# Attention maxima from the high halves in row groups, three heads a launch

**Profiler page.** The page is one execution under the profiler, slowest core; times in us unless marked ns, Lnnn a source line. Parts: engine busy times, 40 slices in busy tenths (PEclk is TensorE's granted clock), DMA queues, the critical chain, the costliest instruction groups (busy, mean ns, idle before and its releaser), DMA issues.

```text
span 2643.6 us, 40723 instructions
## 1 busy us (share of the span) xinstructions
PE 2420.4 (92%) x11856; PEld 820.3 (31%) x11856; DVE 1816.3 (69%) x2799; ACT 1536.3 (58%) x2657; POOL 1872.3 (71%) x563
## 2 busy tenths in 40 slices
PE   5788999899998999999899998999999899999997
PEld 3222323233332332323233332332323233232222
DVE  4887766666766776666676666776666676767664
ACT  2255565565565665665565565665655565566674
POOL 4176876877867877876877867877876877868600
PEclk7899999999999999999999999999999999999999
DMA  3210111111110121111011110021111111110001
GB/s 70 74 41 21 45 41 44 29 25 58 41 57 23 29 62 27 57 41 45 29 25 57 41 58 24 26 65 25 58 41 43 31 25 57 25 57 1 33 1 48
DMA packets 65806, 105.35 MB, mean 40 GB/s; under 512 B 23856, under 2 KB 24624, under 8 KB 65584
## 3 DMA queue, kind: packets, MB, share of 16 engines
q1 hardware_dynamic: 65584, 102.57, 13.7%
HBM read 35.14 MB, written 16.78 MB: 20 GB/s over the span
## 4 chain that ended last, share of the span: by engine, by line
PE 66%; issue 10%; POOL 10%; DVE 7%; ACT 6%; SPq 1%; DMA 0%; POOLq 0%; ACTq 0%; DVEq 0%
PE aux_ps L755 26%; PE pv L755 14%; PE scores_q L755 14%; PE scores_t L755 12%; POOL exp_sum L337 7%; DVE maxima L615 5%; ACT expo L541 3%; POOL pair_sum L323 1%; POOL z_lo L432 1%; ACT pair_sum L478 1%; ACT L578 1%; ACT L546 1%; SPq L358 1%; DVE k_lo L609 0%; ACT aux_ps L481 0%
## 5 line engine op out<-in xcount | busy, mean ns | idle before, releaser
L615 DVE TENSOR_REDUCE maxima<-scores_q 128x1 f32<-128x512 f32 x2010 | 1328.0, 686 | 525.6 <-PE scores_q L755 519.2
L541 ACT ACTIVATE expo<-scores_t 128x512 f32<-128x512 f32 x2048 | 1110.7, 596 | 764.3 <-PE scores_t L755 730.3
L337 POOL TENSOR_TENSOR exp_sum<-exp_sum,expo 128x2048 f32<-128x2048 f32 x300 | 1358.3, 4528 | 56.8 <-ACT expo L541 37.0
L755 PE MATMUL scores_q<-k_stack,q_stack 96*128 96x512 f16 x2010 | 779.0, 388 | 52.3 <-DVE maxima L615 38.0
L755 PE MATMUL scores_t<-q_stack,k_stack 97*128 97x512 f16 x2048 | 700.6, 384 | 37.5 <-ACT expo L541 34.4
L337 POOL TENSOR_TENSOR exp_sum<-expo 128x2048 f32<-128x2048 f32 x60 | 271.9, 4531 | 507.6 <-ACT expo L541 507.6
L755 PE MATMUL pv<-expo,v_tok 128*32 128x512 f32 x4096 | 561.2, 621 | 0.0
L755 PEld LDWEIGHTS scores_q<-k_stack,q_stack 96*128 96x128 f16 x2010 | 195.3, 97 | 776.3 <-DVE maxima L615 467.0
L755 PEld LDWEIGHTS scores_t<-q_stack,k_stack 97*128 97x128 f16 x2048 | 199.8, 99 | 304.9 <-ACT expo L541 108.3
L755 PE MATMUL aux_ps<-pair_sum,mean_ones 128*128 128x512 f32 x256 | 152.9, 685 | 101.7 <-POOL pair_sum L323 101.7
L755 PEld LDWEIGHTS pv<-expo,v_tok 128*32 128x32 f32 x4096 | 81.5, 109 | 241.1 <-issue 213.5
(11 more groups left out here) (91 smaller groups left out, 1965.8 us busy)
## 6 DMA issues: line engine op xcount, KB each, us to landing
x<-in_x_dram SPq DMA_DIRECT2D x16, 1024.0 KB, 4.9
q_stack<-q_hi SPq DMA_DIRECT2D x256, 64.0 KB, 2.0
k_stack<-k_hi SPq DMA_DIRECT2D x256, 64.0 KB, 2.0
y<-in_x_dram SPq DMA_DIRECT2D x16, 1024.0 KB, 5.0
out_dram<-y SPq DMA_DIRECT2D x32, 512.0 KB, 2.8
k_stack<-k_lo SPq DMA_DIRECT2D x128, 64.0 KB, 2.0
q_stack<-q_lo SPq DMA_DIRECT2D x128, 64.0 KB, 2.0
expo<-in_L_conv_W_dram SPq DMA_DIRECT2D x2, 256.0 KB, 4.0
```

Source lines behind the costliest of these rows:

```text
L337: add(exp_sum[:], first, expo[:, t % RING], ALU.add).then_inc(tiles_added, 1)
L541: nc.scalar.activation(expo[:, s % RING, j, :], scores_t[:, (COL_TILES * s + j) % BANKS_T, :], ACT.Exp, scale=SCALE).then_inc(exp_ready, 1)
L615: nc.vector.tensor_reduce(maxima[:, i // HALVES, i % HALVES:i % HALVES + 1], max_bank(n, i)[0], AX.X, ALU.max).then_inc(max_ready, 1)
L755: return nc.tensor.matmul(dst, lhs, rhs, start=start, stop=stop, skip_group_check=True)
```

**Old kernel.**

- median of three runs: 2649.45 us (2646.18 to 2659.08)
- profiled execution: 2645.46 us, span 2643.6 us
- TensorE (PE) busy: 2420.4 us, 92% of the span
- GpSimd (POOL) busy: 1872.3 us, 71%
- VectorE (DVE) busy: 1816.3 us, 69%
- ScalarE (ACT) busy: 1536.3 us, 58%
- mean granted TensorE clock: 0.961

**Task.**

```python
x_tok = jnp.transpose(x.reshape(B, C, H * W), (0, 2, 1))
res = layernorm(x_tok, norm_w, norm_b)
q = jnp.einsum('bsc,hcd->bshd', res, Q_W) + Q_b      # 8 heads of 32
k = jnp.einsum('bsc,hcd->bshd', res, K_W) + K_b
v = jnp.einsum('bsc,hcd->bshd', res, V_W) + V_b
qk = jnp.einsum('bshd,bthd->bhst', q, k) * scale
attn = jax.nn.softmax(qk, axis=-1)
o = jnp.einsum('bhst,bthd->bshd', attn, v)
o = jnp.einsum('bshd,hdc->bsc', o, O_W) + O_b
o = o + x_tok
m = layernorm(o, ln2_w, ln2_b)
m = jax.nn.gelu(m @ W1.T + b1, approximate=False) @ W2.T + b2
out = m + o
```

**Modification.** The maxima are taken from the product of the high halves alone, with a contraction over 32 partitions: the four heads of a group lie in the four row groups of the array, and a launch makes three such matmuls into three PSUM banks, which one reduction reads. Per image there are 43 launches (22 and 21 in the two halves of a step), 1 or 2 a slot. The next launch waits for the reduction before it. The exponentials' scores have two banks instead of three. The stacks are no longer needed for the maxima, so there is one copy of each, and the split parts have two copies. TensorE's order in a slot is written out anew, some auxiliary products are cut in two around a score, some tasks move by a slot, and GpSimd's pair sums stand ahead of its tile sum.

```diff
-BANKS_T = 3
+BANKS_T = 2
+BANKS_Q = 3
...
-    0: ["V0", "V1"], 1: ["SUM3", "NM1"], 2: ["V2"], 3: ["V3"], 4: ["MEAN1_0", "MEAN1_1"], 5: ["O0"], 6: ["O1"],
-    8: ["VAR1_0", "VAR1_1"], 9: ["SUM0"], 10: ["O2"], 11: ["O3"], 12: ["QK0"], 13: ["QK1"], 14: ["MEAN2_0", "MEAN2_1"],
-    15: ["QK2"], 16: ["NM0", "QK3"], 17: ["SUM1"], 18: ["QK4"], 19: ["VAR2_0", "VAR2_1"], 20: ["QK5"], 21: ["W1_0"],
...
+    0: ["V0"], 1: ["SUM3", "NM1"], 2: ["V1"], 3: ["V2"], 4: ["MEAN1_0", "MEAN1_1"], 5: ["O0"], 6: ["O1"], 7: ["V3"],
+    8: ["VAR1_0"], 9: ["SUM0", "VAR1_1"], 10: ["O2"], 11: ["O3"], 12: ["QK0"], 13: ["QK1"], 14: ["QK2"],
+    15: ["MEAN2_0", "MEAN2_1"], 16: ["NM0", "QK3"], 17: ["SUM1"], 18: ["QK4"], 19: ["VAR2_0", "VAR2_1"], 20: ["QK5"],
...
-SQUARES = {4: [(1, 0)], 5: [(1, 1)], 15: [(2, 0), (2, 1)]}
-PAIR_SUMS = {0: [("mean", 1, 0), ("mean", 1, 1)], 5: [("square", 1, 0)], 6: [("square", 1, 1)], 7: [("mean", 2, 0)],
-             12: [("mean", 2, 1)], 16: [("square", 2, 0), ("square", 2, 1)]}
-NORMALISE = {8: [(1, 0), (1, 1)], 19: [(2, 0), (2, 1)]}
+SQUARES = {5: [(1, 0)], 6: [(1, 1)], 16: [(2, 0), (2, 1)]}
+PAIR_SUMS = {0: [("mean", 1, 0), ("mean", 1, 1)], 6: [("square", 1, 0)], 7: [("square", 1, 1)], 8: [("mean", 2, 0)],
+             13: [("mean", 2, 1)], 17: [("square", 2, 0), ("square", 2, 1)]}
+NORMALISE = {9: [(1, 0)], 10: [(1, 1)], 20: [(2, 0), (2, 1)]}
...
             def take_max(n, i):
-                dve.wait_ge(scores_q_ready, A_UNITS * n + i + 1)
-                nc.vector.tensor_reduce(maxima[:, i // HALVES, i % HALVES:i % HALVES + 1], max_bank(n, i)[0],
-                                        AX.X, ALU.max).then_inc(max_ready, 1)
+                of = units(i)
+                dve.wait_ge(scores_q_ready, LAUNCHES * n + i + 1)
+                nc.vector.tensor_reduce(maxima[:, of[0]:of[-1] + 1], scores_q[:, 0:len(of), :], AX.X, ALU.max
+                                        ).then_inc(max_ready, 1)
...
             def scores_for_max(n, par, i):
...
-                at_least(pe, max_ready, A_UNITS // GROUPS * (GROUPS * n) + i + 1 - ring)
-                mm(bank, q_stack[par][0:STACK, h, t * P:(t + 1) * P], k_stack[par][0:STACK, h, half[kh]], True, True
-                   ).then_inc(scores_q_ready, 1)
...
+                g = unit_of_max(units(i)[-1])[0]
+                pe.wait_ge(hi_ready, 8 * n + 4 * (g + 1))
+                at_least(pe, max_ready, LAUNCHES * n + i)
+                for bank, u in enumerate(units(i)):
+                    g, j, t, kh = unit_of_max(u)
+                    last = mm(scores_q[:, bank, :], parts[par][0][0][cols[j], g, t * P:(t + 1) * P],
+                              parts[par][1][0][cols[j], g, half[kh]], True, True)
+                last.then_inc(scores_q_ready, 1)
...
                 for s in range(SLOTS):
-                    if 1 <= s % KT < POOL_TILES and has(b, "attend") and has(b, "next"):
-                        add_tile(pool, nc.gpsimd.tensor_tensor, b, unit_of(s), s % KT)
                     for kind, which, h in PAIR_SUMS.get(s, []):
...
+                    if 1 <= s % KT < POOL_TILES and has(b, "attend") and has(b, "next"):
+                        add_tile(pool, nc.gpsimd.tensor_tensor, b, unit_of(s), s % KT)
...
+                    for j in (0, 1):
+                        if has(b, "attend"):
+                            scores_for_exp(b, s, j)
+                    for n, i in launches[:1]:
+                        scores_for_max(n, n % 2 if isinstance(n, int) else 1 - par, i)
+                    late_times_v(b, par, s)
+                    for task in names[:sums]:
+                        aux_task(task, b, image_of(task, b))
+                    if has(b, "attend"):
+                        scores_for_exp(b, s, 2)
+                    next(split, None)
+                    if has(b, "attend"):
+                        scores_for_exp(b, s, 3)
+                    next(split, None)
+                    for task in names[sums + 1:]:
+                        aux_task(task, b, image_of(task, b))
+                    for n, i in launches[1:]:
+                        scores_for_max(n, n % 2 if isinstance(n, int) else 1 - par, i)
```

More of the change, by code:

```diff
@@ L57 @@
 FIRST_SCHEDULE = {
-    0: ["V0", "V1"], 2: ["V2"], 3: ["V3"], 4: ["MEAN1_0", "MEAN1_1"], 8: ["VAR1_0", "VAR1_1"], 9: ["SUM0"], 11: ["QK0"],
-    12: ["NM1", "QK1"], 14: ["QK2"], 15: ["QK3"], 17: ["SUM1"], 18: ["QK4"], 19: ["QK5"], 23: ["NM0"], 24: ["QK6"],
-    25: ["SUM2"], 26: ["QK7"],
+    0: ["V0", "V1"], 2: ["V2"], 3: ["V3"], 4: ["MEAN1_0", "MEAN1_1"], 8: ["VAR1_0"], 9: ["SUM0", "VAR1_1"],
+    12: ["NM1", "QK0"], 13: ["QK1"], 14: ["QK2"], 15: ["QK3"], 17: ["SUM1"], 18: ["QK4"], 19: ["QK5"], 23: ["NM0"],
+    24: ["QK6"], 25: ["SUM2"], 26: ["QK7"],
 }
-FIRST_JOINS = {12: 1, 23: 0}
+FIRST_JOINS = {11: 1, 22: 0}
 LAYERNORM_PART = {1: "ln1", 2: "mlp"}
@@ L65 @@
 PROLOGUE = LN1 + [f"V{i}" for i in range(4)] + LN1 + ["NM0"]
-PROLOGUE_LAG = 2
-PROLOGUE_AT = {0: ["MEAN1_0", "MEAN1_1"], 14: ["VAR1_0", "VAR1_1"], **{24 + 5 * i: [f"QK{i}"] for i in range(8)}}
+PROLOGUE_AT = {0: ["MEAN1_0", "MEAN1_1"], 5: ["VAR1_0", "VAR1_1"],
+               **{i: [f"QK{n}"] for n, i in enumerate((8, 10, 12, 14, 16, 17, 18, 19))}}
 def at_least(eng, sem, value):
@@ L89, in build @@
     A_UNITS = HEADS * KT * HALVES
-    A_PER_SLOT = A_UNITS // SLOTS
+    LAUNCHES = -(-A_UNITS // BANKS_Q)
+    LAUNCHES_0 = -(-A_UNITS // (GROUPS * BANKS_Q))
     STACK = 3 * D
@@ L93, in build @@
     STACK_DMAS = 6 * COL_TILES
-    assert A_PER_SLOT == COL_TILES and D * COL_TILES == P and STACK == 96 and KB == GROUPS == HALVES == 2 and KT == 8
+    assert BANKS_Q < COL_TILES and D * COL_TILES == P and STACK == 96 and KB == GROUPS == HALVES == 2 and KT == 8
     def unit_of(s):
@@ L124, in tasks, with slot_launches @@
         return [t for s in range(SLOTS) for t in slot_tasks(b, s)]
-    def slot_maxima(b, s):
+    def slot_launches(b, s):
         if not has(b, "next"):
@@ L130, in slot_maxima @@
         if is_first(b):
[L131 to L134, removed]
+            per_slot = (2 * LAUNCHES - LAUNCHES_0) // SLOTS
+            return [divmod(LAUNCHES_0 + per_slot * s + i, LAUNCHES) for i in range(per_slot)]
+        half_step = SLOTS // 2
+        first, count = (0, LAUNCHES_0) if s < half_step else (LAUNCHES_0, LAUNCHES - LAUNCHES_0)
+        at = s % half_step
+        return [(b + 1, i) for i in range(first + count * at // half_step, first + count * (at + 1) // half_step)]
     FULL = len(tasks(1))
@@ L172, in build @@
         scores_t = psum("scores_t", [P, BANKS_T, HALF])
-        scores_q = psum("scores_q", [P, 2, HALF])
+        scores_q = psum("scores_q", [P, BANKS_Q, HALF])
         pv = psum("pv", [P, HALF])
@@ L196, in build @@
         log_var = pair_sum
-        parts = [[sb(f"{n}_{p}", [P, KB, T], F16) for p in ("hi", "lo")] for n in ("q", "k")]
-        q_stack = [sb(f"q_stack{i}", [P, HEADS, T], F16) for i in range(2)]
-        k_stack = [sb(f"k_stack{i}", [P, HEADS, T], F16) for i in range(2)]
+        parts = [[[sb(f"{n}_{p}{i}", [P, KB, T], F16) for p in ("hi", "lo")] for n in ("q", "k")] for i in range(2)]
+        q_stack = sb("q_stack", [P, HEADS, T], F16)
+        k_stack = sb("k_stack", [P, HEADS, T], F16)
         squares = {1: z2, 2: hidden}
@@ L205, in build @@
         attended = sb("attended", [P, GROUPS, T])
-        maxima = sb("maxima", [P, HEADS * KT, HALVES])
+        maxima = sb("maxima", [P, A_UNITS])
         q_max = [sb(f"q_max{i}", [P, COL_TILES * KT]) for i in range(GROUPS)]
@@ L279, in norms, with unit_of_max, units @@
             return HALVES * layernorms(b, which) + h + 1
[L281 to L288, removed]
+        def unit_of_max(u):
+            g, rest = divmod(u, A_UNITS // GROUPS)
+            rest, j = divmod(rest, COL_TILES)
+            t, kh = divmod(rest, HALVES)
+            return g, j, t, kh
+        def units(i):
+            return range(BANKS_Q * i, min(BANKS_Q * (i + 1), A_UNITS))
         def z1_count(b, h):
@@ L348, in load_image, with stack @@
                 sp.dma_start(x1[:], img[n]).then_inc(x1_loaded, 16)
-            def stack(n, par, g, split):
-                wait_used(sp, *split)
+            def stack(par, g):
                 for row, (qp, kp) in enumerate(((0, 0), (0, 1), (1, 0))):
-                    for dst, src in ((q_stack[par], parts[0][qp]), (k_stack[par], parts[1][kp])):
+                    for dst, src in ((q_stack, parts[par][0][qp]), (k_stack, parts[par][1][kp])):
                         for j in range(COL_TILES):
@@ L359, in stack, with load_shift @@
                                          src[cols[j], g, :]).then_inc(stack_loaded[g], 16)
-            def split(b, g):
-                return [aux(b, f"QK{4 * g + i}") for i in (2, 3)]
-            def load_shift(par, g, made):
+            def load_shift(g, made):
                 wait_used(sp, made)
-                dst = q_stack[par][STACK:STACK + 1, g * COL_TILES:(g + 1) * COL_TILES, :]
```

(141 more changed lines are left out.)

8 lines of the change are left out of this document (2 added, 6 removed), and 4 rows, old and new, of the table SCHEDULE.

**After the run.** Change in run time: +10.2%.

The kernel after takes 2920.05 us (median; 2914.11 to 2927.97) against 2648.7 us before. The ratio is 1.1018, 95% interval 1.0979 to 1.1058: the change makes the kernel 10% slower.

The account below looks back on a forecast made before the run. The prediction took TensorE's own time as the bound. Its terms, -160 -90 -90 -15 +230 +45 = -80 us, with smaller terms leaning a little down, led to 2,575 us, range 2,470 to 2,690.

Parts of the forecast that it names:

- TensorE's own time falls by 160 us: TensorE's matmuls: 128 scores in each of 15 images removed (420 us), 43 launches of three added (260 us), net -160 us.
- 0.40 us a launch: TensorE's estimated time per launch of three: one issue interval and two changes of array shape of 0.1 us each.
- the row groups run at once: Assumption for TensorE's launches: row groups overlap as the value products' column groups do; without overlap, over 2,800 us.
- The wait for the pair sums nearly goes: Wait of 101.7 us; square sums come a slot later and stand ahead of GpSimd's tile sum: -90 us.
- 90 us of 130 us of waits for VectorE come back: The maxima, 5% of the chain, were read as about 130 us of waits for VectorE; 90 us given back.
- A new stall of 1.4 us behind each second launch: In 11 slots of an image, the launch after a second one waits for the three-bank reduction: +230 us.
- the other side: Slower case: the slot-end reduction also waits behind VectorE's auxiliary read, stall 2.3 us or more, about 2,710 us; slower 0.24.
- Two score banks cost 45 us: With two score banks instead of three, a slot's second score waits for the last exponential: +45 us.
- The prologue is 15 us shorter: The prologue, before the first step, loses some 15 us.

**Why the prediction was wrong.**

2,575 us was forecast, 74 us less than before (its terms add up to 80 us), and the kernel became 271 us slower. The main cause of the measured outcome is TensorE's new waits for the reductions of the maxima, 284 us more idle time, and the low clock behind these stalls, 176 us more busy time for the same instructions. Three PSUM banks are one buffer, so a launch must wait for the whole reduction of the one before it (1.74 us), and in 11 slots of an image a second launch stands so late that the next is only two scores behind. Two changes, each alone, took most of the stalls away. With the same work and the launches spread evenly, the kernel took 2596.5 us instead of 2920.05 us, and TensorE's wait for the maxima fell from 321.7 us to 66.3 us. With the launches left in place and reductions that read a quarter of the columns (0.55 us each), it took 2500.3 us in its one run, and the wait was 86.4 us. The second cause is the wait for exponentials, 116 us more. Point by point:

- **TensorE's own time falls by 160 us: right in kind, too low, and hidden.** The forecast was too dear with 0.40 us a launch: a launch took 0.32 us in the trace. The likely reason is that the value products right behind most launches change the array's shape in any case. It also counted 15 images; the launches of the sixteenth, in the prologue and the first step, come on top. With the short reductions, at about the clock of the kernel before, TensorE's busy time is 235.6 us less than before. In the kernel after it is only 60 us less, because of the clock. That the row groups run at once, which the forecast assumed, held: 0.39 us for three matmuls.
- **The wait for the pair sums nearly goes, 90 us: right.** It went from 101.7 us to 13.5 us, 88 us. That is not only the slack of a slower kernel, as it was 13.8 and 14.0 us in the two faster ones. Which of its two reasons did it, the later square sums or GpSimd's new order, no run isolated.
- **90 us of 130 us of waits for VectorE come back: wrong, and a fault of reading.** The 130 us were the 5% that the maxima have in the chain of waits. But the table of groups listed just 38.0 us of TensorE's idle time as ended by a reduction. Nothing came back: even with evenly spread launches this wait was 66.3 us. The chain's share is time in which the chain passed through a reduction, and not idle time of TensorE.
- **A new stall of 1.4 us behind each second launch, 230 us: right mechanism, too small.** The waits for the maxima are 321.7 us, 202 of them with a mean of 1.6 us, 284 us more than before; with the 90 us above, the forecast had 140 us for these waits together. It took the bare reduction of 1.7 us less the two scores. The slots where the reduction also stands behind another read on VectorE, 2.4 us after a Q product for example, were kept for the sentence on the other side (stalls of 2.3 us or more, 2,710 us) and not put into the sum. Even that side lay 210 us too low.
- **Two score banks cost 45 us: mis-sized.** The bank alone, taken from the kernel before, costs 24 us, less than forecast. But the wait for exponentials rose by 116 us in the kernel after, from 34.4 us to 150.7 us, and only 26 us of that came with the bank alone; the rest isn't isolated.
- **The prologue is 15 us shorter: too much.** The first score of the first step starts at 123.57 us of the span instead of 123.88 us, 0.3 us earlier.
- **What the sum put at nothing: the clock.** All terms were priced at the clock of the kernel before. After a stall of 2.37 us the trace shows a granted clock of 0.50 for the next 5 us. Over the kernel the time at 1.2 GHz rose from 206 to 571 us. The same instructions kept TensorE busy for 2360.4 us at a mean clock of 0.902 and, with the short reductions, for 2184.8 us at 0.964: 176 us. This is the largest of the misses; the waits for the maxima (140 us forecast, 284 us measured) are the next.

The measured terms are -236 us of TensorE's work at about equal clock, +176 us of clock and +329 us of idle time (maxima +284, exponentials +116, pair sums -88, the rest small): +269 us, and the span grew by 268.7 us. That these add up shows nothing by itself, as a span is busy and idle time together. What shows the cause are the two kernels in which only the places of the launches or only the length of the reductions changed, and the split into -236 and +176 us rests on one run of the second. So the new stalls and what they did to the clock, not the launches themselves, turned a gain into a loss.

The Trainium skill bears on this in "TensorEngine Tiling (Array Packing)". Its section "PSUM Bottleneck" warns that tiling speeds up TensorE but not the emptying of PSUM. By that rule the trace agrees: VectorE was busy with the maxima for 1328.0 us before (2010 of the 2048 reductions) and 1199.0 us after, while TensorE's matmuls for them fell from 779.0 to 283.9 us. Under "Key Properties" the same page of the Trainium skill says that a change of tiling mode drains TensorE. The trace fits that, with 0.31 us from a matmul of 512 float16 columns to the launch of three behind it, where like follows like in 0.22 us.

**What to carry to other kernels.**

When the producer becomes quicker and its buffers are merged into one, the consumer's full duration stands between one launch and the next. Place the launches at equal distances, longer than the consumer's instruction plus what the consumer does before it: here that alone was 323.5 us. Price a stall of TensorE twice, as idle time and as low clock afterwards: here 235.3 us less of waits for the maxima came with 176 us less of busy time. And look up what removed waits can return in the idle time of the engine, not in the chain's share.

**What the runs showed of the hardware.**

- Many stalls of TensorE of 1.3 to 2.4 us, some 11 an image, went with a low clock. Between 400 and 2400 us of the span the waits for reductions were 196.0 us (121 of them, 2.4 us at most) at a mean granted clock of 0.91. They were 13.3 us (0.6 us at most) at 0.96 with the launches spread evenly, and 57.4 us (1.3 us at most) at 0.97 with the short reductions. The waits for exponentials there, up to 4.3 us each, were 110.0, 128.3 and 141.9 us in these three kernels, so they don't account for the difference. Over the whole span TensorE stood at 1.2 GHz for 19.6% after the change, and for 11.8% with the launches spread evenly.
- Matmuls of 32 rows in three row groups ran fully at once: 0.39 us for three, 0.38 us for one of 96 rows. The section "Measured speedup vs the span model" of "TensorE: Matmul & The Clock Gate" in the Trainium skill has four such matmuls 3.07 times as fast as one after the other; no run here has four at once.
- One reduction over three banks took 1.76 us where three of 512 columns, one behind the other, took 3 x 0.61 = 1.83 us: at that pace merging saves almost nothing. Over the kernel VectorE was busy with all its maxima for 1351.9 us before and 1199.0 us after, 11% less.
